# Attention and quantised FFN on eight cores: first group's K, V, rows and half the FFN weight loaded in the middle of the first stage, another order of the work in a slot

**Trace summary.** How to read it: one execution, slowest core, us unless ns; L and a number is a source line. 1 busy time by engine, 2 the same in 40 slices (tenths; PEclk the granted TensorE clock), 3 DMA queues, 4 the chain that set the end, 5 groups by cost and what they waited for, 6 DMA issues and landing times.

```text
span 1452.2 us, 21685 instructions; the slowest of 8 cores (1438.4 to 1452.2 us)
## 1 busy us (share of the span) xinstructions
PE 1347.6 (93%) x7216; PEld 533.5 (37%) x7216; DVE 968.6 (67%) x893; ACT 703.2 (48%) x977; POOL 181.3 (12%) x100
## 2 busy tenths in 40 slices
PE   7888988998999589999999999999999999999999
PEld 3344444444444334423333333333323323232343
DVE  2666647657656444678888686867787988878600
ACT  1233433333333333556666656565666666656400
POOL 0000000000000112312323030220401203030000
PEclk9989999999999799999999999999999999999999
DMA  8636656456553762421332213040403003010120
GB/s 279 195 121 198 182 146 223 160 158 229 165 161 101 241 230 81 152 84 59 115 116 102 72 68 131 8 160 8 160 9 136 32 26 135 9 37 8 37 87 29
DMA packets 83851, 168.78 MB, mean 116 GB/s; under 512 B 5152, under 2 KB 54560, under 8 KB 79136
## 3 DMA queue, kind: packets, MB, share of 16 engines
q1 hardware_dynamic: 83744, 167.40, 34.4%
HBM read 123.34 MB, written 44.04 MB: 115 GB/s over the span
## 4 chain that ended last, share of the span: by engine, by line
PE 72%; DVE 7%; DMA 6%; issue 5%; ACT 4%; SPq 3%; POOL 2%; DVEq 0%; ACTq 0%; POOLq 0%
PE psB L461 28%; PE psB L462 21%; PE psA L462 13%; PE psA L461 9%; DMA arena<-xo 4%; POOL arena L1076 2%; ACT arena L834 2%; ACT arena L805 1%; DMA s_v<-arena 1%; SPq L311 1%; DVE arena L882 1%; DVE arena L867 1%; DMA s_q<-arena 1%; DVE arena L916 1%; DVE arena L868 1%
## 5 line engine op out<-in xcount | busy, mean ns | idle before, releaser
L999 DVE TENSOR_TENSOR arena<-arena 128x2048 f32<-128x2048 f32 (+7 forms) x292 | 603.3, 2066 | 97.6 <-ACT arena L834 58.7
L461 PE MATMUL psB<-arena 128*128 128x512 f32 (+1 forms) x1088 | 512.4, 612 | 14.1 <-DMA arena<-wkv 7.0
L462 PE MATMUL psB<-arena 128*32 128x512 f32 (+9 forms) x3456 | 456.6, 535 | 18.5 <-POOL arena L1076 15.1
L834 ACT ACTIVATE arena<-psA 128x1024 f32<-128x1024 f32 x344 | 341.9, 1021 | 197.1 <-PE psA L462 101.5
L462 PE MATMUL psA<-arena 32*128 32x512 f32 (+7 forms) x1792 | 322.8, 565 | 13.7 <-DMA arena<-s_v 11.2
L461 PEld LDWEIGHTS psB<-arena 128*128 128x128 f32 x1088 | 198.5, 195 | 287.2 <-issue 285.9
L461 PE MATMUL psA<-arena 128*128 128x512 f32 x496 | 234.7, 628 | 44.7 <-DVE arena L910 21.4
L1076 POOL TENSOR_TENSOR arena<-arena 128x512 f32<-128x512 f32 (+1 forms) x80 | 130.5, 1636 | 1132.1 <-ACT arena L834 1114.1
L462 PEld LDWEIGHTS psB<-arena 128*32 128x32 f32 (+1 forms) x3456 | 138.2, 128 | 265.4 <-issue 255.2
L834 ACT ACTIVATE arena<-psB 128x1024 f32<-128x1024 f32 x168 | 171.6, 1021 | 97.2 <-PE psA L462 93.2
L462 PEld LDWEIGHTS psA<-arena 32*128 32x128 f32 (+1 forms) x1792 | 111.9, 181 | 162.0 <-issue 157.2
(11 more groups left out here) (69 smaller groups left out, 530.3 us busy)
## 6 DMA issues: line engine op xcount, KB each, us to landing
arena<-xt SPq DMA_DIRECT2D x8, 2048.0 KB, 12.0
arena<-xr SPq DMA_DIRECT2D x32, 512.0 KB, 6.5
arena<-xo SPq DMA_DIRECT2D x32, 512.0 KB, 6.3
s_v<-arena SPq DMA_DIRECT2D x32, 256.0 KB, 5.0
s_k<-arena SPq DMA_DIRECT2D x32, 256.0 KB, 3.2
s_x<-arena SPq DMA_DIRECT2D x16, 512.0 KB, 4.0
arena<-s_x SPq DMA_DIRECT2D x16, 512.0 KB, 5.6
out<-arena SPq DMA_DIRECT2D x32, 256.0 KB, 2.4
```

The lines of the kernel that those rows point to most:

```text
L461: return e.matmul(out, w, x, start=start, stop=stop)
L462: return e.matmul(out, w, x, start=start, stop=stop, skip_group_check=True, tile_position=tp)
L834: e.activation(A(o, 1024), bank3(2 * (k % 3), 0, [[1, 1024]]), AF.Exp).then_inc(a_e, 1)
L999: t = e.tensor_tensor(a3, a3, A3(src + ec, [[512, 4], [1, w]]), OP.add)
```

**Starting point.**

| what | value |
|---|---|
| time, median of 3 runs | 1483.58 us (1463.26 to 1506.56) |
| the profiled execution's own time | 1453.73 us |
| span of its slowest core | 1452.2 us (all cores 1438.4 to 1452.2) |
| PE, DVE, ACT busy, share of the span | 93%, 67%, 48% |
| PE waits between 100 and 470 us | for DVE line 910: 20.4 us in 7; for ACT line 805: 19.5 us in 6 |
| PE, DVE, ACT busy in 240 to 300 us | 53.38, 37.41, 22.38 us; granted clock 0.94 |
| one row tile's statistics on DVE (lines 855 to 858) | 302.70 to 304.55 us |
| K/V load that landed last ahead of the second stage | issued at 478.02 us, 8.72 us to landing |

**Reference program.**

```python
x = L0_attn_x                        # (4, 4096, 1024) float32
xn = layernorm(x)
# attention: 16 heads of 64, causal
q = rms_norm(heads(xn @ Wq)); kv = xn @ Wkv               # 128 latents
k = rms_norm(heads(kv @ Wk)); v = heads(kv @ Wv)          # 32 wide each
scores = einsum(q[..., :32], k) / 8, causal mask; probs = softmax(scores)
attn = pad(einsum(probs, v), 32) @ Wo
# FFN: rows and weight rounded to a 6-bit grid in blocks of 32, then dequantised
ffn = dequant(mx_quantize(xn)) @ dequant(mx_quantize(weight)).T + bias
out = x + attn + ffn
```

**Modification.** The loads of quads 0 and 1 (queries, keys, values), of the four quantised row tiles of the first FFN blocks, of two of their four residual tiles (`xo`) and of the first half of the quantised weight are issued in slots 16, 17, 18, 19 and 28 of the first stage. In the kernel before they are issued behind the last slot, quad 1 behind the stores of all tiles. The FFN blocks start with block 0 of the second stage, before with block 2. Keys of group 0 lie side by side in one buffer, and the two halves of the buffer of transposed rows change places, so that the loads have free space. The semaphore of the residual tiles becomes two. In a slot TensorE makes keys, values and query transposes ahead of the next chunk's latents, and ScalarE its parts in the same order. VectorE takes the row statistics behind the query and key sums, and scales query and key rows ahead of the quantiser; before, it scaled them behind the quantiser's first part.

```diff
--- before.py
+++ after.py
-F_BLOCK = {2 + f: f for f in range(8)}
+F_BLOCK = {f: f for f in range(8)}
...
+        def k_at(q):
+            return KV0 + 1024 * (q % 2) if q < 4 else (KV0 if q % 2 else KV1)
+
         def f_act(t):
             return KV0 + 2048 + 1024 * (t % 2) + 4096 * (t // 2)
 
         def f_x(t):
-            return KV1 + 2048 + 1024 * (t % 2) + 4096 * (t // 2)
-
-        def kv_tile(q, tile, w, off=0):
-            return A(KVB[q % 2] + 128 * tile + off, w)
+            return KV1 + (6144 + 1024 * t if t < 2 else 2048 + 1024 * (t - 2))
...
-            stored(8)
-            load_quad(0)
-            for i in range(2):
-                e.wait_ge(st_x[i], 16 * 3)
-            for t in range(4):
-                e.dma_start(out=A(f_act(t), 1024), in_=s_x[t]).then_inc(fa_ld, 16)
+                if n == 16:
+                    for i in range(2):
+                        e.wait_ge(st_k[i], 16 * 4)
+                        e.wait_ge(st_v[i], 16 * 4)
+                        e.wait_ge(st_q[i], 16 * 2)
+                    load_quad(0)
+                if n == 17:
+                    load_quad(1)
+                if n == 18:
+                    for i in range(2):
+                        e.wait_ge(st_x[i], 16 * 3)
+                    for t in range(4):
+                        e.dma_start(out=A(f_act(t), 1024), in_=s_x[t]).then_inc(fa_ld, 16)
+                if n == 19:
+                    for t in range(2):
+                        e.dma_start(out=A(f_x(t), 1024), in_=d_xo[t]).then_inc(fx_ld[0], 16)
+                if n == 28:
+                    for i in range(2):
+                        e.wait_ge(st_x[i], 16 * 6)
+                    e.wait_ge(p_qb, 14)
+                    load_wd(0)
...
             store_q(14)
             store_k(31)
+            e.wait_ge(p_tx, 48)
+            e.wait_ge(p_qb, NO)
             for i in range(2):
                 e.wait_ge(st_x[i], 16 * 12)
-            e.wait_ge(p_tx, 48)
-            e.wait_ge(p_qb, NO)
-            load_wd(0)
+                e.wait_ge(st_k[i], 16 * 16)
+                e.wait_ge(st_v[i], 16 * 16)
+            e.wait_ge(st_q[0], 16 * 8)
+            load_wd(1)
             store_q(15)
-            stored(NT)
-            load_quad(1)
-            for t in range(4):
-                e.dma_start(out=A(f_x(t), 1024), in_=d_xo[t]).then_inc(fx_ld, 16)
-            load_wd(1)
+            for t in (2, 3):
+                e.dma_start(out=A(f_x(t), 1024), in_=d_xo[t]).then_inc(fx_ld[1], 16)
+            e.wait_ge(st_q[1], 16 * 8)
             for half in range(2):
                 e.dma_start(out=A3(W + 6144 * half + 4096, [[512, 4], [1, 512]]), in_=d_wo[half]).then_inc(w_ld, 16)
...
             for n in range(NT):
                 c, i = n // 4, n % 4
-                if i == 3 and 1 <= c < 7:
-                    latents(c + 1)
                 if n >= 4 and n < NT - 1:
                     keys_values(n)
                 if n % 2 == 1 and n >= 3:
                     query_transposes((n - 3) // 2)
+                if i == 3 and 1 <= c < 7:
+                    latents(c + 1)
                 if n < 2:
                     e.wait_ge(v_wc, 2 + n)
                 queries(n)
...
@@ -779,10 +788,10 @@
                 qn = n % 2 == 0 and n >= 2
                 if qn:
                     query_squares(n // 2 - 1)
+                if 4 <= n < NT:
+                    key_values(n)
                 if i == 3 and 1 <= c < 7:
                     latent_copy(c + 1)
-                if 4 <= n < NT:
-                    key_values(n)
                 if qn:
                     query_norm(n // 2 - 1)
                 t = job_in(n)
@@ -952,12 +961,16 @@
             own_stats(0)
             for n in range(NT + 1):
                 qn = n % 2 == 0 and n >= 2
-                if 4 <= n and n + 1 < NT:
-                    stats(n + 1)
                 if qn:
                     query_sums(n // 2 - 1)
                 if 4 <= n < NT:
                     key_sums(n)
+                if 4 <= n and n + 1 < NT:
+                    stats(n + 1)
+                if qn:
+                    query_rows(n // 2 - 1)
+                if 4 <= n < NT:
+                    key_rows(n)
                 if n % 2 == 1 and n >= 3:
                     query_copy((n - 3) // 2)
                 t = job_in(n)
@@ -965,11 +978,6 @@
                     quant_scale(t)
                     if t + 1 < 24:
                         own_stats(t + 1)
-                if qn:
-                    query_rows(n // 2 - 1)
-                if 4 <= n < NT:
-                    key_rows(n)
-                if t is not None:
                     quant_rows(t)
             query_copy(15)
 
@@ -1028,8 +1036,8 @@
             def ffn_rows(f):
                 half, t = f // 4, f % 4
-                if f == 0:
-                    e.wait_ge(fx_ld, 64)
+                if f in (0, 2):
+                    e.wait_ge(fx_ld[f // 2], 32)
                 e.wait_ge(p_f, f + 1)
                 fx = A(f_x(t) + 512 * half, 512)
                 e.tensor_tensor(fx, bank(7), fx, OP.add).then_inc(v_f, 1)
```

More of the change, by code:

```diff
@@ L221, in build_nc @@
         e_ln, gain, qg_c, kg_c, e_tie = [A(SM + i, 1) for i in range(5)]
-        KVB = [KV0, KV1]
         ident = A(IDN, 128)
@@ L244, in build_nc @@
         wd_ld = [sem(f"wd_ld{i}") for i in range(2)]
-        fa_ld, fx_ld, st_f = sem("fa_ld"), sem("fx_ld"), [sem(f"st_f{i}") for i in range(2)]
+        fa_ld, fx_ld, st_f = sem("fa_ld"), [sem("fx_ld0"), sem("fx_ld1")], [sem(f"st_f{i}") for i in range(2)]
         xt_ld = [sem(f"xt_ld{i}") for i in range(2)]
@@ L298, in _ @@
             e.dma_start(out=A3(WKV, [[128, 8], [1, 128]]), in_=d_wkv[:]).then_inc(wkv_ld, 16)
-            e.dma_start(out=A3(XT, [[512, 8], [1, 512]]), in_=d_xt[0]).then_inc(xt_ld[0], 16)
+            e.dma_start(out=A3(XT + 4096, [[512, 8], [1, 512]]), in_=d_xt[0]).then_inc(xt_ld[0], 16)
             e.dma_start(out=A(XR, 1024), in_=d_xr[0]).then_inc(xr_ld[0], 16)
@@ L305, in _ @@
             e.dma_start(out=kg_c, in_=d_kg[:]).then_inc(c_ld, 16)
-            e.dma_start(out=A3(XT + 4096, [[512, 8], [1, 512]]), in_=d_xt[1]).then_inc(xt_ld[1], 16)
+            e.dma_start(out=A3(XT, [[512, 8], [1, 512]]), in_=d_xt[1]).then_inc(xt_ld[1], 16)
             e.dma_start(out=A(XR + 1024, 1024), in_=d_xr[1]).then_inc(xr_ld[1], 16)
@@ L345, in store_v, with load_quad, load_wd @@
                             in_=A3(VST + 512 * (n % 2), [[128, 4], [1, 128]])).then_inc(st_v[n % 2], 16)
+            def load_quad(q):
+                g, quad = q // 4, q % 4
+                w = 1024 * (g + 1)
+                b = k_at(q)
+                e.dma_start(out=A(QB + 512 * (q % 2), 512), in_=s_q[:, q, :]).then_inc(kv_ld[q % 2], 16)
+                e.dma_start(out=A(b, w), in_=s_k[:, quad, 0:w]).then_inc(kv_ld[q % 2], 16)
+                e.dma_start(out=A(b + 4096, w), in_=s_v[:, quad, 0:w]).then_inc(kv_ld[q % 2], 16)
+            def load_wd(half):
+                e.dma_start(out=A3(W + 6144 * half, [[512, 8], [1, 512]]), in_=s_w[half]).then_inc(wd_ld[half], 16)
             for n in range(4):
@@ L355, in _ @@
                     e.wait_ge(p_qb, 2 * c)
-                    e.dma_start(out=A3(XT + 4096 * ((c + 1) % 2), [[512, 8], [1, 512]]),
+                    e.dma_start(out=A3(XT + 4096 * (c % 2), [[512, 8], [1, 512]]),
                                 in_=d_xt[c + 1]).then_inc(xt_ld[(c + 1) % 2], 16)
@@ L372, in _ @@
                     store_x(job_in(n - 1))
[L374 to L382, removed]
-                for i in range(2):
-                    e.wait_ge(st_k[i], 8 * n_tiles)
-                    e.wait_ge(st_v[i], 8 * n_tiles)
-                    e.wait_ge(st_q[i], 4 * n_tiles)
@@ L388, in load_wd @@
-            def load_wd(half):
-                e.dma_start(out=A3(W + 6144 * half, [[512, 8], [1, 512]]), in_=s_w[half]).then_inc(wd_ld[half], 16)
-            stored(8)
-            load_quad(0)
-            for i in range(2):
-                e.wait_ge(st_x[i], 16 * 3)
-            for t in range(4):
-                e.dma_start(out=A(f_act(t), 1024), in_=s_x[t]).then_inc(fa_ld, 16)
+                if n == 16:
[4 more added lines that the diff above has]
+                    load_quad(0)
@@ L479, in latents @@
                 for k in range(8):
-                    t = mm(bank(0), A(WKV + 128 * k, 128), A(XT + 4096 * (c % 2) + 512 * k, 512),
+                    t = mm(bank(0), A(WKV + 128 * k, 128), A(XT + 4096 * (1 - c % 2) + 512 * k, 512),
                            k == 0, k == 7)
@@ L506, in queries @@
                 for k in range(8):
-                    own = A(XT + 4096 * (c % 2) + 512 * k + 256 * (j % 2) + 64, 128)
+                    own = A(XT + 4096 * (1 - c % 2) + 512 * k + 256 * (j % 2) + 64, 128)
                     t = mm(bank(qb), own, A(WQ + 1024 * k + 512 * half, 512), k == 0, k == 7)
@@ L595, in scores @@
                             t = mm(bank(2 * (k % 3) + r % 2, ec, w),
```

(4 more changed lines are left out.)

**Forecast.** The prediction took two waits around the stage join and, in the first stage, mostly a VectorE chain as deciding the time. It summed 22 us off and 18 on to 4 us faster: 1479 us, range 1450 to 1500.

**Effect.** New time over old: 1.0124, so slower.

The changed kernel takes 1491.22 us (median of 22 runs, 1473.61 to 1650.21), the kernel before on the same chips 1471.33 us (22 runs, 1457.04 to 1532.46). The ratio is 1.0124, with a 95% interval of 1.0087 to 1.016: slower by about 18 us.

A forecast was written before the change was run, and what follows sets the result against it.

The forecast's parts named there:

- The wait for loads at the join goes away, 11 us: Join of the stages: TensorE's 11.15 us idle for the first group's last keys and values goes, about 11 us off.
- Another 11 us from the first FFN blocks: Second stage: 4 us off for the first FFN rows' wait, about 3 us of small waits, 4 us of clock.
- VectorE's chain sets the chunk, and the new order lays work onto it: First stage: mostly a VectorE chain sets the 54.11 us chunk; the new order adds about 5 us, less 1 us.
- The way named for a much faster kernel: First stage, rival: early key rows free TensorE and both waits of a chunk go; the kernel takes 1440 us.
- A chunk gets about 2 us longer, six of them 12 us: First stage: each four-slot chunk gets about 2 us longer, 12 us on for six chunks.
- 2.2 us of TensorE work off the chain, 3 us of clock in all: First stage: early keys, values and query transposes take about 2.2 us off the chain; TensorE's merged longer wait costs about 3 us.
- The way named for the slow side: Before each latents stage, a long wait lowers the clock through 14 us of matmuls: 3 to 5 us per chunk, 1500 us.
- Loads in the middle, 3 us: Middle of the first stage: the 7.5 MB of loads moved there add about 3 us.

**Why the prediction was wrong.**

The forecast was 1479 us, 4 us faster, in a range of 1450 to 1500 us. The time of 1491.22 us is inside the range, but it moved the other way: 1.24% slower than the kernel before, with an interval (1.0087 to 1.016) clear of 1.

**The main cause of the slowdown is VectorE's new order in the slots of the first stage.** It makes a chunk (four slots, 512 rows) take about 61 us instead of 54 to 58, and the seven chunks 38.1 us longer on core 7 (416.7 against 378.6 us). With the new order of all three engines alone in the kernel before, the loads untouched, two executions took 1510.25 and 1511.82 us beside 1468.04 and 1473.62 us. With the early loads and FFN blocks alone, in the old order, they took 1464.21 and 1469.05 us. With VectorE's old order put back alone in the changed kernel, chunks came to 53 to 54 us (58 with the loads) on core 6, which kept its clock. That execution as a whole still took 1481.45 us, with six cores at a granted clock of 0.79 to 0.81 for most of that stage, so VectorE's part is shown by the chunks and not by the time of the kernel.

Step by step:

- **The wait for loads at the join goes away, 11 us.** Right. TensorE waited 11.15 us (11.29 on core 7) for the first group's keys and values before, and 0.35 us after; first scores came 10.9 us sooner after the end of the first stage.
- **Another 11 us from the first FFN blocks: a 3.99 us wait, small waits, 4 us of clock.** Mis-sized: from the first scores to the end core 7 gained 1.8 us. The first FFN result came 14.2 us sooner behind the first scores, but the two blocks without FFN only moved from the front of the group to its end, and the stretch from the last FFN result to the last values of the first group of query rows is 12.8 us longer (22.6 against 9.8 us). Of the rest, 2.63 and 1.39 us went to new waits for the last query rows and their copy, which had hidden behind the wait for loads, and behind these waits the granted clock was 0.50 again, so that the first FFN matmuls took 8.80 us for 7.13.
- **VectorE's chain sets the chunk, and the new order lays work onto it.** Right in kind: TensorE, 85% busy in that stretch, is not what bounds it. The way named for a much faster kernel, early key rows that free TensorE, did not happen: with the new order alone its waits for key rows doubled, from 20.4 to 38.1 us.
- **A chunk gets about 2 us longer, six of them 12 us.** This is the step that failed; it got 6.8 us longer on the chunk of slots 20 to 23 (60.95 against 54.11 us) and 5.9 us in the mean of core 7's six full chunks, 35 us, and the shorter last one, which had been left out, took another 2.9 us. The chain from the query sums to the third slot's own-row statistics grew by 6.5 us, where 4 were forecast. I had priced the moved statistics (1.85 us), the rows (1.3 us) and 1 us twice for ScalarE's inverse root of the sums, an estimate for which no row was given. That wait is 1.42 us, twice, and there were three handoffs (one engine waiting for the other's result) that I did not count: 0.56 us for the key squares, 1.14 us for the query squares behind ScalarE's copies, and 1.47 us for the rounded rows where the rows that used to fill this time left 0.87 us before. Each half of the new order costs by itself: with the statistics alone put back a chunk is 58.7 us, with the rows alone put back 56.8 us on one core and 59.2 us on two, where 16 instructions of the queries took 7.03 us. How they share the cost stays open.
- **2.2 us of TensorE work off the chain, 3 us of clock in all.** The clock is the second term that was mis-sized. The work did come off: only the latents and the queries stand behind the copies. But behind the idle time (5.52 and 2.99 us) the granted clock was 0.50, and the latents took 9.54 us for 7.0. That gives back 2.5 us in each chunk, 15 us in six. With matmuls that nobody needs put into this idle time the latents took 7.11 us in two of three chunks, of 58.5 and 58.8 us, until the clock fell to 0.81 for the rest of that stage. The way named for the slow side, 3 to 5 us of clock per chunk and 1500 us, had the mechanism and a size somewhat too large; it belonged into the sum.
- **Loads in the middle, 3 us.** Alone, in the old order, they cost about 6 us in one chunk (60.4 us beside 53 to 56). In the changed kernel core 7 shows under 1 us (62.17 beside 61.5), the other cores 2 to 4.5 us, with waits of VectorE for the late rows of 1.25 us on core 7, 3.82 us on core 0 and 4.84 us on core 2. That is near the forecast.
- **Left out: the first slots.** There the early query rows helped. Before, TensorE waited 5.06 us for them ahead of slot 3's queries, and those took 9.01 us; after, 0.49 and 7.03 us. With this, 7.0 of the 9.4 us by which slot 4 began sooner are told; the other 2.5 us were there at slot 2 already, and the starts of the cores differ by as much.

On core 7 the terms are -9.4, +38.1, -10.9 and -1.8, together +16.0 us, where the forecast had 22 us off and 18 on.

**What to carry to other kernels.**

When an in-order engine sets the length of a loop through a chain with another engine, write its work down in order with all handoffs: work that fills the wait of a handoff is free where it stands, and moving it costs its own length and the wait that it covered. An engine that waits for a result (here TensorE for key rows) need not be helped by an earlier result where the producer is itself the chain: here the wait moved and grew. And a move of work off the path of an idling TensorE has to be priced with the clock after the idle time, since here 2.2 us saved came back as 2.5 us of slower matmuls.

**What the runs showed of the hardware.**

With TensorE's idle time filled, all eight cores ran at a granted clock of 0.81 between 366 and 396 us, TensorE busy for 30.00 us of 30, and 16 instructions took 8.58 us for 7.03. With VectorE's old order put back in the changed kernel, cores 0 to 5 ran at 0.79 to 0.81 in the same 132 us in which cores 6 and 7 had 0.96 and 0.95. The kernel before, with two waits of about 3 us in each chunk, has a mean granted clock of 0.97 in a chunk of core 7 (324 to 378 us). So closing all of TensorE's waits on eight cores need not bring their sum. What brings the 0.81 on was not parted: it came in runs without the filled idle time too.
